# Moving the B/C spread behind the first half of a slot's feed-forward work in an 8-core Mamba + MoE block

## The diff under test

The spread comes after the first feed-forward half.

From slot 0 to slot 62 `spread(slot + 1)` no longer stands at the head of the slot: it comes after the early small products and the first half of the slot's feed-forward work, ahead of the small products amid. In slot -1 the order is as it was. Nothing else changes, on any engine.

```diff
@@ -818,10 +818,13 @@
                 if -1 <= slot < STEPS - 1:
                     if slot == -1:
                         smalls(slot, EARLY)
-                    spread(slot + 1)
+                    if slot < 0:
+                        spread(slot + 1)
                 if slot != -1:
                     smalls(slot, EARLY)
                 feed_forward(m, q, 0)
+                if 0 <= slot < STEPS - 1:
+                    spread(slot + 1)
                 smalls(slot, AMID)
                 feed_forward(m, q, 1)
                 smalls(slot, LATE)
```

## The program it belongs to

```python
# x: (8, 1024, 256); 16 states; all float32
h = layernorm(x) * (1 + ca) + sa
# Mamba
x_ssm, x_gate = split(h @ W_in + b_in)
x_conv = silu(causal_depthwise_conv(x_ssm, conv_w, conv_b))      # 4 taps
Bm, Cm = split(x_conv @ W_bc + b_bc)                              # 16 states each
dt = softplus(x_conv @ W_dt + b_dt)
def step(h, inp):                                                 # scan over time
    dA = exp(dtt[:, :, None] * -exp(A_log))
    h = h * dA + (dtt * xt)[:, :, None] * Bt[:, None, :]
    y = einsum('bdn,bn->bd', h, Ct) + xt * D
x = x + ga * layernorm(silu(x_gate) * y @ W_out + b_out + h)
# feed-forward, on h = layernorm(x) * (1 + cb) + sb
xn = layernorm(h)
abel = gelu(xn @ aw1 + ab1) @ aw2 + ab2                           # 256 -> 1024 -> 256
moe = top-2 of 6 experts, each gelu(xn @ ew1 + eb1) @ ew2 + eb2   # 256 -> 512 -> 256
nonabel = moe @ expm(G0) @ expm(G1) @ expm(G2) @ expm(G3)
gate = sigmoid([abel, nonabel] @ gc_w + gc_b)
out = x + gb * (h + abel * (1 - gate) + nonabel * gate)
```

## The kernel as it stood

| | us |
|---|---|
| median of three executions | 481.87 (481.1 to 483.03) |
| profiled execution: its time | 480.82 |
| profiled execution: span of the slowest core | 479.2 |
| TensorE busy | 379.0 (79%) |
| VectorE busy | 353.8 (74%) |
| ScalarE busy | 306.4 (64%) |
| GpSimd busy | 239.8 (50%) |

### Profiler output for the unedited kernel

One profiled execution on the slowest core, in us unless ns is written; L12 is line 12 of the kernel. 1 busy time (PEld: TensorE's weight loads), 2 busy tenths in 40 slices (PEclk: granted clock), 3 DMA queues, 4 the chain that ended last, 5 costly groups with the idle time before them and its releaser, 6 DMA issues. The chain is left out here.

```text
span 479.2 us, 7292 instructions; the slowest of 8 cores (466.7 to 479.2 us)
## 1 busy us (share of the span) xinstructions
PE 379.0 (79%) x2416; PEld 300.4 (63%) x2416; DVE 353.8 (74%) x619; ACT 306.4 (64%) x704; POOL 239.8 (50%) x229
## 2 busy tenths in 40 slices
PE   3098685678998678999797897776798988898992
PEld 3057564557777556778575685565576867677781
DVE  2056999944568787989999988999998998333333
ACT  1137664677998587897575889578267572284721
POOL 2004254766379554757756675496348582122400
PEclk9999795767888776888787899899879999799998
DMA  8881211313031000000000000000000000000000
GB/s 216 227 195 3 89 44 44 90 45 130 4 127 47 0 0 2 1 1 1 0 3 1 1 2 1 23 0 2 0 1 1 24 2 1 0 2 23 0 2 22
DMA packets 21825, 16.52 MB, mean 34 GB/s; under 512 B 9622, under 2 KB 18972, under 8 KB 21788
## 3 DMA queue, kind: packets, MB, share of 16 engines
q1 hardware_dynamic: 19340, 13.96, 10.9%
q10 hardware_dynamic: 2448, 2.10, 1.4%
HBM read 15.00 MB, written 1.05 MB: 33 GB/s over the span
## 5 line engine op out<-in xcount | busy, mean ns | idle before, releaser
L552 POOL TENSOR_TENSOR y<-y,ring 128x512 f32<-128x512 f32 x63 | 81.2, 1288 | 41.6 <-DVE ring L1374 41.4
L759 PE MATMUL hp<-xn,w1h 128*128 128x256 f16 x512 | 94.5, 296 | 9.4 <-issue 7.0
L1010 ACT ACTIVATE full<-hp,b 128x256 f32<-128x256 f32 x128 | 61.4, 479 | 51.9 <-PE hp L759 48.4
L494 POOL TENSOR_TENSOR hid<-full,hid 128x512 f16<-128x512 f32 x44 | 51.8, 1179 | 64.1 <-ACT hid L1011 64.0
L1368 DVE TENSOR_TENSOR_SCAN ring<-ring,state,u_bank 128x256 f32<-128x256 f32 x96 | 69.0, 736 | 4.4
L759 PEld LDWEIGHTS hp<-xn,w1h 128*128 128x128 f16 x512 | 52.0, 106 | 25.1 <-issue 8.4
L1011 ACT ACTIVATE hid<-hp,b 128x256 f16<-128x256 f32 x128 | 61.6, 481 | 0.0
L1362 DVE TENSOR_TENSOR u_bank<-dtx,bc_bank 128x512 f32<-128x512 f32 x64 | 44.0, 688 | 19.1 <-PE bc_bank L644 19.1
L911 ACT ACTIVATE ring<-dts,neg_a 128x256 f32<-128x256 f32 x128 | 54.9, 496 | 1.6
L759 PE MATMUL hp<-xn,w1l 128*128 128x256 f16 x256 | 54.0, 296 | 0.0
L780 PE MATMUL ep<-weh,hid 128*128 128x256 f16 x192 | 48.7, 290 | 2.3 <-DVE na L1272 2.3
(11 more groups left out here) (243 smaller groups left out, 814.4 us busy)
## 6 DMA issues: line engine op xcount, KB each, us to landing
stg<-in_L_ffn_ew_dram SPq DMA_DIRECT2D x12, 512.0 KB, 3.5
stg<-in_L_ffn_aw_dram SPq DMA_DIRECT2D x4, 512.0 KB, 8.2
xr<-in_L_attn_x_dram SPq DMA_DIRECT2D x4, 256.0 KB, 8.3
ring<-in_L_wmod_dram SPq DMA_DIRECT2D x1, 1024.0 KB, 7.8
out_dram<-nr SPq DMA_DIRECT2D x4, 256.0 KB, 2.2
ring<-in_L_wmod_dram SPq DMA_DIRECT2D x1, 512.0 KB, 5.9
ring<-in_L_attn_W_in_dram SPq DMA_DIRECT2D x1, 512.0 KB, 6.6
hid<-in_L_ffn_gens_dram ACTq DMA_DIRECT2D x2, 256.0 KB, 5.9
```

Source lines behind the costliest of these rows:

```text
L494: G.tensor_tensor(hidl[:, j % 4, mm, :], full[:, p % FULL, :, :], hidh[:, j % 4, mm, :], ALU.subtract).then_inc(s_hlo_p, 1)
L552: G.tensor_tensor(y[:, sc % 2, :, :], y[:, sc % 2, :, :], product(i), ALU.add).then_inc(s_y, 1)
L759: last = M(o, wpart[:, k, ms], xpart[:, k, :], start=(i == 0), stop=(i == 5))
L1010: A(full[:, p % FULL, tile, :], src, ACT.Gelu, bias=b1[:, h:h + 1], scale=1.0 / WS)
```

## Forecast, written ahead of the run

VectorE was taken to bound the stretch from the first feed-forward slot to about 390 us. Recoverable VectorE waits of 1.2 and 1.8 us gave a gain of 0 to 3, say 1.4: 481.87 - 1.4 = 480.5 us, range 475.5 to 486.

## On the chip

Run time went up by 1.2%.

| | before | with the change |
|---|---|---|
| median of four executions, us | 481.49 (479.51 to 483.03) | 487.06 (485.59 to 487.95) |
| ratio, 95% interval | | 1.0115 [1.0068, 1.0162] |
| profiled execution: time / span of the slowest core, us | 480.82 / 479.2 | 487.95 / 486.4 |

Ratios in this study leave out executions in which one die ran over 1% longer than the other at a lower clock or whose time was over 1.5% above the fastest of their kernel, while medians are of all executions; here neither was so, and none was left out.

What follows compares the result with a forecast made beforehand.

Steps and rivals of the forecast that it cites:

- the sum: VectorE's losses to late feed-forward work, 1.2 us for ScalarE and 1.8 us for a spread: gain 0 to 3 us.
- its strongest rival: Stalled early work delays queued spreads; VectorE waits some 0.3 us in 20 of 42 slots: 488 us; slower chance 0.23.
- The step on lateness: In feed-forward slots a first half delays the spread 1.3 to 2.6 us; one had 4.5 us to spare; most bear it.
- The step on TensorE's time given back: From 170 to 390 us, most of TensorE's 15.2 us at spreads returns as waiting elsewhere; VectorE's own work is unchanged.
- the two gains counted: VectorE's waits from 170 to 390 us: low-part subtractions 1.2 us for ScalarE, and 1.8 us for one spread.
- The gathered gaps: Later rival, from the experiments: longer TensorE gaps halve the clock at slots 54 to 55 and 59; 484 to 488 us.

## Afterwards

### Why the prediction of 480.5 us was wrong

**What was forecast.** The prediction was 480.5 us (475.5 to 486), a small gain, for making the spread (the two matmuls that bring B and C of one scan step to all partitions) later in TensorE's order; measured was 487.06 us, 1.15% slower.

**The main cause of the slow-down is a long stretch of lower granted clock, where the time hangs on TensorE.** In the profiled execution of the changed kernel four of eight cores stood at a granted clock of 0.81 for most of about 260 to 421 us. They took 482.4 to 486.4 us, the other four, with the same program in the same execution, 469.5 to 476.5 us; 9.2 us of the difference arise from scan step 38 on. All four executions of the first measurement, that of 487.06 us, had cores with a mean clock under 0.85, in different pairs each time, so that neither a core's data nor its place is behind it, and the time is that of the slowest of eight cores, so one pair is enough. Where no core was under 0.85 the same changed kernel was faster than the one before beside it, in two further measurements: in all ten executions of one, 477.95 against 480.41 us (ratio 0.9949 [0.9922, 0.9976]), and in ten of twelve of the other, 476.2 to 480.8 us (0.9948 [0.9915, 0.9981]); the two left, with such cores, took 495.34 and 483.52 us. The kernel before isn't spared: one of its executions took 489.25 us, with four cores at 0.80 to 0.85 that took 482.4 to 487.7 us.

**The step that failed: the sum took the clock as given.** It had terms for VectorE's waits only, at the clock of the trace before, it put the tail behind the scan at no change because it has no spreads, and its strongest rival was VectorE waiting for spreads. No term and no rival said that a core's granted clock may stand at 0.81 for over 100 us where that costs time. In the four low cores the tail took 92.7 to 96.2 us; before it took 89.6 to 89.8 us in seven cores and 92.6 us in one. The trace before had shown the level: all eight cores had 128 to 142 us at 0.81, between about 85 and 295 us. From step 22 to 38 it cost little: two cores of the changed kernel had a mean clock of 0.80 and took 82.6 and 83.2 us, the six others at 0.86 to 0.90 took 81.4 to 84.3 us. From step 38 to 48 it cost something in both kernels: before, cores 0 to 3, at 0.81 until about 295 us, took 52.0 to 52.6 us, and cores 4 to 7, which had left that level by 249 us, 49.6 to 51.0 us. From step 54 on and through the 90 us behind the scan TensorE is on the path of the changed kernel, and there the same level costs time. In the chain of work that ended last TensorE had 10 to 11% of the span in every core before; with the change it has 16 to 17% in the four cores at the higher clock and 19 to 21% in the four others, here the slowest core:

```profile
PE 21%; ACT 4%; DVE 3%; issue 2%; POOL 0%; DVEq 0%
```

The Trainium skill states in "TensorE: Matmul & The Clock Gate", under "Seeing it yourself", that a peak-current limiter takes the whole die to 13/16 of the clock, 81.2%, once three of its cores run dense matmuls. The level agrees with the 0.81 of these rows. That it holds for a whole die doesn't: in the profiled execution with the change cores 0 and 1 never had it, and cores 2 and 3 of the same die had it for 272 us. In that of the kernel before the four cores of a die did have it together.

**The step on lateness was too hopeful, but this is not what made the time.** The prediction held that most slots would bear a later spread, and named the opposite as the rival, at 488 us. VectorE's waits for spreads did rise, from step 22 on from none in any core before to 4.0 to 8.9 us a core: some 2.4 to 3.2 us for the spread of step 23 in every core, 2.6 us for that of step 42 in all four cores at the low clock, 0.7 to 1.7 us for that of step 56 in seven of eight. So the mechanism of the rival is real, but that its 488 us lies near the measured 487.06 is luck. The wait for spread 42 is part of what the low clock cost: cores at the higher clock don't have it in this execution. Lateness without the low clock doesn't explain the result: the changed kernel waits 5.9 us for spreads on a core that finishes in 475.8 us, in the measurement in which it was faster. With TensorE waiting for the bank at the head of the slot as before and only the spread late, the kernel took 482.81 us against 479.94 (1.0054 [1.0016, 1.0092]), so lateness alone cost about 0.5% on the chip of that run.

**The step on TensorE's time given back was right.** The prediction held that most of the 15.2 us of waits would be handed back as waiting elsewhere. The waits at spreads fell to 5.5 us on the slowest core, and in slot 52 TensorE now waits in one piece for VectorE's eviction, here on core 1:

```profile
327.70 0.39 PE L780 MATMUL ep<-weh,hid 128*128 128x256 f16 x1 [4.52 <-DVE na L1275]
```

TensorE's gaps of at least 0.5 us from 165 to 400 us add up to 32.6 to 35.9 us in the eight cores before and to 36.9 to 40.3 us in the four cores at the higher clock after (27.4 to 36.2 us in the four others, whose TensorE is busy for longer).

**Of the two gains counted, one came.** The sum counted what VectorE's low-part subtractions waited for ScalarE, 1.2 us, and a wait of 1.8 us for a spread. The first fell, from 0.7 to 1.3 us a core to 0 to 0.6. The second stands at 169.72 us, ahead of the first feed-forward slot, and is still there after the change, 1.49 us on the slowest core; a later spread could not have shortened it.

**The gathered gaps were a rival that fell.** Behind the longer gaps the granted clock goes to half (1.2 GHz) in slots 52 and 54 in most cores, and the steps 48 to 63 took 71.2 to 71.9 us even in cores without the 0.81, against 67.0 to 70.9 us before. But the repeat in which the change was faster shows the same (71.6 to 71.9 us in six cores, 68.5 and 68.8 us in two). Filling three gaps with idle matmuls brought steps 54 to 60 on one core from 30.3 to 28.6 us, but on average over the cores the 0.9 us gained in steps 48 to 63 was lost in the tail, where the clock then fell: 478.33 us, where the unfilled kernel beside it took 477.95.

**What stays open.** Whether the change brings on the 0.81 so late, or the chip of the first measurement does, isn't settled. On the two chips on which the changed kernel ran again, 2 of its 22 executions had a core under 0.85 and none of 36 of the kernel before; on the chip on which three variants of the change ran, 2 of 25 of the kernel before had one and 4 of 31 of the variants. That is too few to tell. Only one execution of the kernel before in the first measurement has its clocks on record, and it has no such core. Nor is it shown where the 0.5% gain of the two further measurements arises: there is no trace of the kernel before from those, and moving the spread in only the output slots or only the hidden slots gave none (1.0042 [1.0006, 1.0078] and 1.0028 [0.999, 1.0065]), on another chip.

### What to carry to other kernels

When a program runs on all cores and the time is that of the slowest, list span and granted clock of every core before explaining a difference of 1%: two groups of cores with the same program and different clocks mean that the order of the code isn't the first suspect. Price a lower clock by where it falls: 0.81 cost nothing to be seen from step 22 to 38 here, and 9.2 us from step 38 on. Taking a wait away from an engine that is ahead here moved the wait to the next place at which it depends on the slower engine, and gathered several short gaps into one of 4.5 us.

### What the runs showed of the hardware

The granted clock of 0.81 came and went by pairs of cores (0 and 1, 2 and 3, 4 and 5, 6 and 7) in the profiled execution of the changed kernel's first measurement, in stretches of more than 100 us with short falls to half: cores 2 and 3 had it from about 106 to 247 and from 260 to 421 us, cores 6 and 7 from 34 to 194 and from 261 to 421, cores 4 and 5 only from 33 to 191, cores 0 and 1 never. In the profiled execution of the kernel before the four cores of a die had it together: cores 0 to 3 from about 134 to 295 us, cores 4 to 7 from 85 to 249. Behind a gap of 4.5 us ahead of slot 52's work TensorE's granted clock over that step was 0.51 to 0.76 in the four cores that had such a gap in the first of these executions. More matmul work in the gaps did not bring on more of the 0.81: with 62 more matmuls two cores of the profiled execution had it for 132 and 146 us, without them two cores for 136 and 143 us, and in neither case had any core of ten executions a mean clock under 0.85.
